# The opening of a transformer layer: order of the first loads, of block 1's normalisation and of the router's preparation

### What does this kernel compute?

```python
# per sequence: x is 2048 x 1024, H = 8 heads, K = 64
x = x + attn(layernorm(x), Mq, Mk, Mv)     # q,k: reshape(8, 2048, 64); v: reshape(8, 2048, 128)
#   w = softmax(q k^T * 0.125, axis=2)     # normalised over the queries
#   attn = w v, reshaped to 2048 x 1024
x = x + ffn(layernorm(x))
#   base = x W^T
#   proj = l2norm(x Wp^T + bp); logits = proj @ l2norm(sim) * exp(min(temp, CLAMP_MAX))
#   one of four experts (ranks 1, 2, 4, 8) adds softmax weight * (x Wd^T) Wu^T
```

### Which lines change?

On the sync queue block 2's tokens are issued right behind block 1's, and one constant is issued behind two others. GpSimd, which issues all weight loads, first waits until block 0's tokens have landed. TensorE averages the statistics of block 1 between k and q of block 0, no longer behind the second pair of scores; ScalarE takes block 1's logarithm and power before q is evacuated, and also copies the swapped k, which VectorE did. In slot 0 the products between the scores start one pair earlier, and the products of the preparation go from pairs 1, 8 to 12 to pairs 7, 10 to 14. VectorE takes block 2's statistics before the evacuations of U0 and U1, and block 2's normalisation before that of U3. The preparation's last part is cut in two, and its second half goes to slot 1.

```diff
-FIRST = {-2: ("N",), -1: ("K0", "K1", "Q0", "Q1", "N"),
+FIRST = {-2: ("N",), -1: ("K0", "K1", "N", "Q0", "Q1"),
...
             load_tokens(1)
+            load_tokens(2)
             e.dma_start(simx, dr["simx"].ap()).then_inc(W["simx"], 16)
             e.dma_start(tmpt[:, 0:1], dr["tempw"].ap()).then_inc(W["tempw"], 16)
-            load_tokens(2)
             e.dma_start(wpn[:], dr["wpn"].ap()).then_inc(W["wpn"], 16)
-            e.dma_start(cst[:], dr["cst"].ap()).then_inc(W["cst"], 16)
             e.dma_start(bcol, dr["bcol"].ap()).then_inc(W["bcol"], 16)
             e.dma_start(brow32, dr["brow"].ap()).then_inc(W["brow"], 16)
+            e.dma_start(cst[:], dr["cst"].ap()).then_inc(W["cst"], 16)
...
         def gpsimd_prog(e):
+
+            wait_parity(e, x_in, 0, 16)
             e.dma_start(identp[:], dr["identc"].ap()).then_inc(W["identc"], 16)
...
             e.wait_ge(d_c, 3)
-            e.wait_ge(W["identc"], 16)
             first_means(-2)
             keys(-1, 0)
             keys(-1, 1)
+            first_means(-1)
             queries(-1, 0)
...
                 scores(0, pair)
-                if pair == 1:
-                    first_means(-1)
+                if pair == 7:
                     prep_norm()
-                if 8 <= pair < 12:
-                    prep_logits(2 * pair - 16, 2)
-                if pair == 12:
+                if 10 <= pair < 14:
+                    prep_logits(2 * pair - 20, 2)
+                if pair == 14:
                     prep_bias()
-                if pair >= 2:
-                    first_blocks(7 * pair - 14, 7 if pair < 15 else 5)
-                if pair == 9:
+                if pair >= 1:
+                    first_blocks(7 * pair - 7, 7 if pair < 14 else 5 if pair == 14 else 0)
+                if pair == 8:
                     first_means(0)
...
-            e.wait_ge(p_ks, 2)
-            e.tensor_copy(ks[0][:], ps_x[0][:]).then_inc(d_ks, 1)
             first_variance(-1)
...
-            prep_start()
             keys(0, 0)
             keys(0, 1)
             queries(0, 0)
-            prep_scale()
             queries(0, 1)
+            first_stats(2)
+            prep_start()
             values(0, 0, 0, "U")
             values(0, 1, 0, "U")
-            first_stats(2)
+            prep_scale()
+            first_variance(0)
             values(0, 2, 0, "U")
-            first_variance(0)
-            values(0, 3, 0, "U")
             first_apply(2, 0)
             first_apply(2, 1)
+            values(0, 3, 0, "U")
             transpose_h1(2, 0)
             transpose_h1(2, 1)
             values(0, 0)
             values(0, 1)
-            prep_weights()
             values(0, 2)
             values(0, 3)
+            prep_columns()
...
             queries(t, 1)
+            prep_row()
             first_stats(t + 2)
...
             first_norm(0)
+            first_norm(1)
             queries(-1, 0)
+            e.wait_ge(p_ks, 2)
+            e.copy(ks[0][:], ps_x[0][:]).then_inc(a_ks, 1)
             queries(-1, 1)
-            exps(0, 0, 4)
-            first_norm(1)
-            exps(0, 4, 2)
+            exps(0, 0, 15)
             prep()
-            exps(0, 6, 16)
+            exps(0, 15, 6)
             first_norm(2)
-            exps(0, 22, 10)
+            exps(0, 21, 11)
```

More of the change, by code:

```diff
@@ L274, in build_program @@
         d_ge = sem("d_ge")
-        d_ks = sem("d_ks")
         d_y = sem("d_y")
@@ L286, in build_program @@
         a_ge = sem("a_ge")
+        a_ks = sem("a_ks")
         a_pp0 = sem("a_pp0")
@@ L329, in wait_swapped @@
             if b == 0:
-                e.wait_ge(d_ks, 1)
+                e.wait_ge(a_ks, 1)
             else:
@@ L650, in swap_first @@
             def swap_first(u):
+                if u == 0:
+                    e.wait_ge(W["identc"], 16)
                 read_out(e, -1, f"K{u}")
@@ L1103, in prep_scale, with prep_columns @@
                                 ).then_inc(d_pp, 1)
-            def prep_weights():
+            def prep_columns():
                 e.wait_ge(p_pp, 2)
                 e.wait_ge(W["brow"], 16)
-                e.wait_ge(W["cst"], 16)
                 e.wait_ge(W["wpd"], 16)
@@ L1113, in prep_weights, with prep_row @@
                 e.tensor_copy(brow32[:, 271:286], ps_o[:, 120:135]).then_inc(d_pp, 1)
+            def prep_row():
+                e.wait_ge(W["cst"], 16)
                 e.wait_ge(d_pp, 5)
@@ L1387, in scalar_prog @@
                 queries(t, 1)
-                exps(t, 9, 6)
+                exps(t, 9, 5)
                 first_norm(t + 2)
+                exps(t, 14, 1)
                 squares(t, 0)
```

### What does the profiler show before the change?

One profiled execution on the slowest core, in us unless ns is written; L12 is line 12 of the kernel. 1 busy time (PEld: TensorE's weight loads), 2 busy tenths in 40 slices (PEclk: granted clock), 3 DMA queues, 4 the chain that ended last, 5 costly groups with the idle time before them and its releaser, 6 DMA issues.

```text
span 882.8 us, 17129 instructions; the slowest of 8 cores (878.7 to 882.8 us)
## 1 busy us (share of the span) xinstructions
PE 817.8 (93%) x5162; PEld 431.0 (49%) x5162; DVE 497.6 (56%) x1092; ACT 604.7 (68%) x1281; POOL 206.1 (23%) x172
## 2 busy tenths in 40 slices
PE   0598996999999999999999999999999999998986
PEld 0353543464554546464554546464555546443554
DVE  4426355556566657556556657656556656353544
ACT  0266883777777777777777777777777777788410
POOL 1000023131304123131304113131304113131350
PEclk9889997999999999999999999999999999999998
DMA  9922720031221212030221313021121202020202
GB/s 179 219 42 78 138 97 12 3 113 43 77 80 49 108 49 109 1 132 26 78 79 49 109 49 108 1 104 53 68 89 49 108 1 109 1 86 12 96 1 96
DMA packets 12887, 63.99 MB, mean 72 GB/s; under 512 B 2048, under 2 KB 3584, under 8 KB 6144
## 3 DMA queue, kind: packets, MB, share of 16 engines
q1 hardware_dynamic: 10752, 55.69, 18.1%
q0 software_dynamic: 2048, 7.21, 5.0%
HBM read 49.39 MB, written 16.78 MB: 75 GB/s over the span
## 4 chain that ended last, share of the span: by engine, by line
PE 83%; issue 6%; ACT 5%; DMA 3%; DVE 2%; POOL 1%; ACTq 0%; POOLq 0%; DVEq 0%; SPq 0%
PE ps_x L491 14%; PE ps_o L531 13%; PE ps_m L508 12%; PE ps_m L628 12%; PE ps_o L533 11%; PE ps_m L598 6%; PE ps_m L580 6%; ACT s_E L1279 4%; PE ps_m L561 2%; DMA s_x<-xn 2%; PE ps_m L544 2%; PE ps_m L633 1%; DMA s_xg<-xn 1%; DVE s_h1g L960 1%; PE ps_m L647 0%
## 5 line engine op out<-in xcount | busy, mean ns | idle before, releaser
L1279 ACT ACTIVATE s_E<-ps_x 128x1024 bf16<-128x1024 f32 x512 | 520.3, 1021 | 193.9 <-PE ps_x L493 193.0
L531 PE MATMUL ps_o<-s_E,s_vs 128*128 128x512 bf16 x512 | 195.7, 382 | 1.3 <-DVE s_vs L877 1.2
L533 PE MATMUL ps_o<-s_E,s_vs 128*128 128x512 bf16 x512 | 194.5, 380 | 0.0
L508 PE MATMUL ps_m<-s_wv,s_h1T 128*128 128x512 bf16 x512 | 123.5, 382 | 1.5 <-DVE s_vr L859 1.5
L440 POOL TENSOR_TENSOR s_xsq<-s_x 128x1024 f32<-128x1024 f32 x16 | 30.3, 1895 | 402.4 <-DVE s_x L1010 402.4
L628 PE MATMUL ps_m<-s_h,s_wwt 128*128 128x256 bf16 x960 | 123.2, 275 | 0.0
L491 PE MATMUL ps_x<-s_qn,s_ks 64*128 64x512 bf16 x256 | 97.1, 379 | 8.8 <-ACT s_E L1279 8.8
L628 PEld LDWEIGHTS ps_m<-s_h,s_wwt 128*128 128x128 bf16 x960 | 91.2, 99 | 26.7 <-issue 13.2
L491 PE MATMUL ps_x<-s_qn,s_kn 64*128 64x512 bf16 x256 | 99.7, 390 | 3.0 <-ACT s_E L1279 2.2
L1279 ACT ACTIVATION_READ_ACCUMULATOR s_E<-ps_x 128x1 f32 x512 | 102.2, 200 | 0.0
L493 PE MATMUL ps_x<-s_qn,s_ks 64*128 64x512 bf16 x256 | 99.8, 390 | 0.0
(11 more groups left out here) (128 smaller groups left out, 995.4 us busy)
## 6 DMA issues: line engine op xcount, KB each, us to landing
s_x<-xt SPq DMA_DIRECT2D x16, 1024.0 KB, 5.5
s_xg<-xn SPq DMA_DIRECT2D x15, 1024.0 KB, 4.9
y<-s_x SPq DMA_DIRECT2D x15, 1024.0 KB, 4.4
s_ks<-s_kn SPq DMA_DIRECT2D x30, 128.0 KB, 3.5
s_wv<-wv POOLq DMA_DIRECT2D x1, 2048.0 KB, 35.7
s_wwt<-wwt POOLq DMA_DIRECT2D x1, 2048.0 KB, 19.6
s_wk<-wk POOLq DMA_DIRECT2D x1, 1024.0 KB, 15.2
s_wq<-wq POOLq DMA_DIRECT2D x1, 1024.0 KB, 22.7
```

Of the source, the lines that this page charges most:

```text
L508: mm = e.matmul(out[:], h1T[b % 2][:, d, tt * 128:(tt + 1) * 128], wv[:, d * 1024 + s * 512:d * 1024 + (s + 1) * 512], start=(d == 0), sto ...
L531: e.matmul(ps_o[:, 0:512], w, et[:, 0:512], start=(i % 16 == 0), stop=(i % 16 == 15))
L533: e.matmul(ps_o[:, 512:1024], w, et[:, 512:1024], start=(i % 16 == 0), stop=(i % 16 == 15)).then_inc(p_o, 1)
L1279: e.activation(etile(g), ps_x[g % 2][:], AF.Exp, bias=0.0, scale=SCALE, accum_out=spart[b % 2][:, i:i + 1]).then_inc(a_e, 1)
```

### How fast was the old version?

| what | us |
| --- | --- |
| median of the runs before | 885.24 |
| the profiled execution's own time | 884.39 |
| its span on the slowest core | 882.8 |
| TensorE matmul busy | 817.8 (93%) |
| ScalarE busy | 604.7 (68%) |
| VectorE busy | 497.6 (56%) |
| first score product begins | 35.10 |
| row sums of block 0 begin, the end of slot 0 | 90.23 |

### Faster or slower?

The edit saved 1.2% of the run time.

The kernel after takes 874.1 us (median; 873.6 to 874.3) where the kernel before took 885.1 us (884.2 to 885.2). The ratio is 0.9879, with a 95% interval of 0.9864 to 0.9895: faster by 1.2%, or 11 us. In some executions the cores of a die ran at a lower granted clock and took some per cent longer; all times and ratios here are of the other executions alone.

The account below looks back on a forecast made before the run. TensorE was taken to bound the sixteen slots behind the first 90 us. Gains of 1.5 + 7.2 + 1.5 + 2.5 = 12.7 us, less 2 us, left about 11 us: 874 us, 867.5 to 880 us 8 times in 10.

Parts of the forecast that it names:

- the opening: Start to the first scores: first scores 1.5 us earlier, with the wait for the second block's statistics out of the way.
- the later slots: Slots behind the first 90 us: no gain of their own forecast; time won earlier moves the end one for one.
- The normalisation in slot 0: Slot 0: block 1's normalisation and the preparation behind it move away, returning ScalarE's idle time, 7.2 us.
- The clock behind it: Slot 0, granted clock 0.50 from 40 to 50 us: idle time costs clock too; about 1.5 us more comes back.
- The rest of slot 0: Slot 0: 2.5 us won from the wait for block 2's statistics, 2 us taken off for the U3 cast.
- The wait for block 2's statistics: Slot 0: a second wait of 2.79 us should mostly go, as the statistics move ahead of two evacuations; 2.5 us.
- The evacuation of U3 behind block 2's normalisation: Slot 0, VectorE: U3's cast stands behind 2.67 us of normalisation; TensorE needs that bank for values; 2 us taken off.
- q's weights would land near 26 or 27 us: Opening: weights start some 5 us later but land hardly before 28.53 us, when q's products began in the kernel before.
- the first tokens 2 us earlier: Opening: the first tokens, loaded alone, land about 2 us earlier.
- the wait for the second block's tokens: Opening: the wait for the second block's statistics is out of the way, part of first scores 1.5 us earlier.
- The second half of the preparation in slot 1: Slot 1: nothing taken off for the last preparation there.
- Everything behind is a chain of sixteen like slots: Behind the first 90 us: TensorE bounds the slots, so time won in front moves the end one for one.

### Why was the prediction right in its number and wrong in its sum?

The time was forecast as 874 us and measured as 874.1. The direction and the main cause in slot 0 were right. That the number fits so closely is luck: two terms, the opening and the later slots, were wrong by 4 to 5 us each and cancelled.

The main cause of the outcome is two moves, each shown alone and together. With block 1's normalisation alone taken out of the stream of scores, the kernel took 878.9 us instead of 884.7 (ratio 0.9935). With ScalarE's logarithm and power alone moved one exponential forward in every later slot, it took 879.4 us (0.9941). Both together, with the old loads and the old preparation, gave 873.2 us (0.9872), as much as the whole change (0.9879).

**The normalisation in slot 0: right. The clock behind it: in part.** The forecast put 7.2 us for ScalarE's idle time and 1.5 us for the low clock, 8.7 us. Moved alone, this normalisation shortened slot 0 by 7.6 us (means of eight cores). That it was the normalisation and not the preparation, which the trace names as what TensorE waited for, was shown by moving the preparation alone: ratio 1.0003, and TensorE then stood 5.49 us for the transposed block itself. A wait is put down to what came last; what stands next in line becomes visible only when the first is gone.

On the clock: before, the granted clock was 0.50 from 40 to 50 us on the slowest core, after TensorE had stood 7.2 us, and fourteen products took 3.17 us; in the kernel after the same fourteen take 1.70 us at a granted clock of 1.00. Those are the two levels of 1.2 and 2.4 GHz. The Trainium skill ("TensorE: Matmul & The Clock Gate", part 1 on the clock gate) states these two levels, and the trace agrees: 3.17 is 1.9 times 1.70. But with the normalisation moved alone the fourteen products still took 3.17 us on the slowest core, and the granted clock from 40 to 50 us was 0.83 to 0.91 on the eight cores, 0.50 to 0.60 before. The full change has 1.00 there on seven of eight, and without GpSimd's wait for block 0's tokens on five; which of its parts brings that is not shown.

**The rest of slot 0, 2.5 us won and 2 us lost by the forecast: it won more, and the loss was too large.** In the full change slot 0 is 43.6 us, 2.6 us shorter than with the normalisation moved alone (46.1 us), where the two terms leave 0.5 us. The wait for block 2's statistics, forecast to give back 2.5 us, has gone: TensorE stood 1.49 us for them before. The evacuation of U3 behind block 2's normalisation, put at 2 us, costs TensorE a wait of 0.59 us. Two waits that the forecast did not have came in their place: 1.11 us for the preparation, which VectorE now reaches behind block 2's statistics, and 1.05 us for the evacuation of U2, which now stands behind block 2's variance. One of 1.46 us for an evacuation behind the transposes has gone. How the 2.6 us divide among these is not shown by a run.

**The opening, 1.5 us earlier forecast: wrong.** The first exponential came 3.1 us later (mean of eight cores; 5.1 us on the slowest). The prediction said that q's weights would land near 26 or 27 us. On the slowest core they were issued at 9.57 us instead of 2.80 and landed 22.5 us later, at 32.1 us; q's products began at 32.36 us. The step that failed is the belief that a later start would be made up by an emptier channel: issue to landing took 22.7 us before and 22.5 us after. By the means of the cores the issue moved by 6.0 us and the landing by 4.9 us, so 1.1 us was made up. Nor were the first tokens 2 us earlier: VectorE could begin with them 1.0 us earlier on the slowest core, 0.6 us by the means. What the forecast had right is that the wait for the second block's tokens goes: on the slowest core they landed 6.4 us after their issue instead of 15.1. The weights took its place.

With GpSimd's wait taken out again, the first exponential came 1.7 us earlier. The other 1.4 us come with block 1's normalisation, which alone, under the old loads, made the first exponential 1.1 us later. Its averages stand in front of q and take 0.6 us there; the remainder was not separated. The time hardly moved without GpSimd's wait, 873.1 against 874.1 us, within the intervals.

Before, the transfer of the first tokens ran beside that of the weights. The Trainium skill ("DMA: Bandwidth & Descriptors", on queues, rings and completion order) says that each DMA engine takes turns between the queues that have work. By that rule the tokens should gain from being alone; the trace agrees in direction, by no more than 1.0 us.

**The second half of the preparation in slot 1, nothing forecast: wrong by 1.5 us.** Slot 1 lasts 41.9 us instead of 40.4. VectorE's timeline of the kernel after, and below it TensorE's, show what goes with it:

```profile
102.54 0.46 DVE L1123 TENSOR_TENSOR s_pa<-s_pa,s_brow 128x286 f32<-128x286 f32 x1
...
104.03 2.70 DVE L930 BATCH_NORM_STATS2 s_bnst<-s_xg 128x6 f32<-128x256 f32 x8
...
107.82 1.29 DVE L1013 TENSOR_TENSOR s_x<-s_x,ps_o 128x512 f32<-128x512 f32 x2
```

```profile
109.36 0.38 PE L533 MATMUL ps_o<-s_E,s_vs 128*128 128x512 bf16 x1 [1.19 <-ACT s_E L1284]
```

The four operations on the bias row stand ahead of block 3's statistics and of the first addition of the attention output. That addition starts 23.8 us after block 1's first exponential (84.05 us), before 21.8 us. The second half of block 0's output begins 0.25 us after its end, and TensorE stands 1.19 us before that; the trace puts this down to an exponential, and the kernel before has no such wait there. All three kernels with this order have slots 1 of 41.9 to 42.2 us, the five without it 40.4 to 40.7 us. The order in slot 1 was not put back alone, so the cause is argued from these rows.

**"Everything behind is a chain of sixteen like slots that TensorE bounds, so time won there should move the end one for one": wrong, and the largest omission.** The change has one more line in the slots, and the prediction gave it no term. TensorE was busy 93% of the span, but in each steady slot it waited once, mostly 0.22 us, because ScalarE did three small functions in a row in front of one exponential; in the slot of block 5 the wait was 0.29 us, and the two score products started 0.68 us apart instead of 0.22. Moved forward by one exponential, two of the three fall into a time in which ScalarE waits anyway. That is 0.40 us in a steady slot and 4.4 us over slots 2 to 14. Put back in the full change, the blocks were 49.69 us apart again and the kernel took 879.7 us.

In sum, by means of the cores: +3.1 (opening) - 10.2 (slot 0) + 1.5 (slot 1) - 4.4 (slots 2 to 14) - 1.7 (rest) = -11.7 us (-11.6 before rounding). The last term stays open in part: the stretch behind slot 14 was also shorter, by 0.7 us, with the order in the slots alone. In the full change a stage near the end has a higher granted clock: in the 15 us that begin 60 us behind the last block's first exponential it is 1.00 on seven of the eight cores, and 0.89 on all eight before. What sets it was not tried.

### What carries over to other kernels?

A line that runs in every slot weighs more than its size: 0.4 us in each slot was worth nearly half of an 11 us gain, so every hunk of a diff wants a term, even a short one if it stands in the loop. Here small functions on the engine that feeds the bottleneck cost nothing where it already waited for its input, and 0.4 us in front of the instruction whose result frees the bottleneck's buffer. And a large transfer issued later need not be paid back by its neighbour's head start: here q's weights were issued 6.0 us later and landed 4.9 us later, while the tokens left alone came 0.6 us earlier (means of eight cores).

### What was unexpected of the hardware?

The first megabyte of tokens, loaded alone, let the statistics begin at 7.0 us, and beside the weights at 7.65 us (means of eight cores; 7.82 and 8.80 us on the slowest), although k's and q's weights were under way beside them there. And waits of TensorE far shorter than 7 us could be followed by a low clock: with the normalisation moved alone, TensorE waited 1.65 us for block 2's statistics, the granted clock of that stage was 0.68 where the stage ahead had 1.00, and seven products took 3.15 us, against 1.67 us for seven such products of the kernel after:

```profile
59.00 1.67 PE L510 MATMUL ps_m<-s_wv,s_h1T 128*128 128x512 bf16 x7
```

```profile
60.00:70.00 10.00, 8.35 (x35) 4.08 (x32) 3.26 (x18) 4.08 (x10) 0.00 (x0) 0.68 0.01 2
```

The first row is from the timeline of the kernel after, the second from the busy time by stage of the kernel with the normalisation moved alone, slowest core; its sixth figure behind the window's length is the granted clock. It is not a rule: on the other seven cores of that execution TensorE waited 1.5 to 1.64 us at the same place, and the granted clock from 60 to 70 us was 1.00 on all of them. What decides it was not found.
